# Transfers of the linear stage issued by the sync engine, and the perceiver's context keys and values made in the routing stage

### What is the reference?

```python
x = x + linear_attention(norm(x))                 # across the batch axis, 16 heads of queries
x = x + cross_attention(norm(x), ctx)             # keys, values = ctx @ Wk + bk, ctx @ Wv + bv
x = x + experts(norm(x))                          # top-1 of 8, relu, hidden 1024
x = x + window_attention(norm(x))                 # causal, window 64
# the perceiver
xn = layernorm(ctx, ln_x_g, ln_x_b)               # depends on ctx alone
ln = layernorm(norm(x), ln_l_g, ln_l_b)
kv = concatenate([xn @ Wkv.T, ln @ Wlkv.T], axis=1)
q  = ln @ Wq.T
k, v = kv[..., :INNER], kv[..., INNER:]           # 4 heads of 64
attn = softmax(where(mask, rmsnorm(q) * SCALE @ rmsnorm(k).T, -big))
x = x + (attn @ v) @ Wo.T + bo
x = x + routed_ffn(x)                             # one of 8 experts per sequence
```

### Which lines change?

In the linear stage the sync engine issues the context's loads and stores, each expert weight (1 MB) is issued in a pipeline step of its own instead of all at once, and the query projection no longer waits for the copies of the turned context. The cross attention loads the raw context, computes its statistics beside those of the latents, normalises it on GpSimd and stores it (`cn_dram`). The routing stage loads it again, turns and projects two items before its loop and the others behind it, and stores the projected keys and values (`pair_dram`). The perceiver loads those, 256 KB an item, and drops its own normalisation, transposes, copies and projection of the context.

```diff
 # linear_attention, sync
+            for step in range(N + 4):
+                if 2 <= step < N + 2:
+                    n, slot = step - 2, step % 2
+                    sp.wait_ge(values_copied, n + 1)
+                    sp.dma_start(k.ctx_t_dram[n], ctx_t[:, slot]).then_inc(kept[slot], 16)
+                    sp.dma_start(k.values_dram[n], values[:, slot]).then_inc(kept[slot], 16)
+                    expert_weights(n)
+                if 1 <= step < N - 1:
+                    n, slot = step - 1, (step - 1) % 2
+                    sp.wait_ge(xt_ready, n + 1)
+                    sp.dma_start(token[:, slot, :], k.ctx_tok[n + 2]).then_inc(token_loaded[slot], 16)
+                if step >= 4:
+                    n = step - 4
+                    sp.wait_ge(x1_ready, n + 1)
+                    sp.dma_start(k.x1_dram[n * P:(n + 1) * P, :], row(k.x, n)).then_inc(stored, 16)
 # linear_attention, scalar
-                    nc.scalar.copy(xn_t[:, s, :], p_xt[:, 0:D])
+                    nc.scalar.copy(xn_t[:, s, :], p_xt[:, 0:D]).then_inc(xt_copied, 1)
...
-                    nc.scalar.copy(ctx_t[0:C - P, s, 1, :], p_xt[0:C - P, D + P:2 * D]).then_inc(xt_copied, 1)
-                    if not isinstance(st.pair, int) or n + 2 <= N:
-                        act.dma_start(token[:, s, :], ...).then_inc(token_loaded[s], 16)
+                    nc.scalar.copy(ctx_t[0:C - P, s, 1, :], p_xt[0:C - P, D + P:2 * D]).then_inc(ctx_copied, 1)
 # softmax_attention(k, 0): vector, then gpsimd
-                    nc.vector.bn_stats(stats[:], row(k.x, n)).then_inc(ln, 1)
+                    t = nc.vector.bn_stats(stats[:, 0, :], row(k.x, n))
+                    if cross:
+                        dve.wait_ge(token_loaded[s], 16 * (st.use(0) + 1))
+                        t = nc.vector.bn_stats(stats[:, 1, :], token[:, s, :])
+                    t.then_inc(ln, 1)
...
+                        nc.gpsimd.tensor_scalar(cn[:, n % 2, :], token[:, n % 2, :], mv[:, 1, 0:1], rstd[:, 1:2],
+                                                ALU.subtract, ALU.mult).then_inc(cn_ready, 1)
 # route, sync
+            for b in range(2):
+                sp.dma_start(cn[:, b, :], k.cn_dram[b]).then_inc(cn_loaded[b], 16)
+            for b in range(N):
+                if 1 <= b < N - 1:
+                    sp.wait_ge(ct_ready, b)
+                    sp.dma_start(cn[:, (b + 1) % 2, :], k.cn_dram[b + 1]).then_inc(cn_loaded[(b + 1) % 2], 16)
+                sp.wait_ge(pair_copied, b + 1)
+                sp.dma_start(k.pair_dram[b], pair[:, b % 2, :]).then_inc(kept[b % 2], 16)
 # route, scalar
+            def context_copied(b):
+                act.wait_ge(ct_ready, b + 1)
+                after(act, pair_ready, b - 1)
+                for i, rows in enumerate((P, C - P)):
+                    t = nc.scalar.activation(c_t[0:rows, b % 2, i, :], p_ct[0:rows, i * P:(i + 1) * P], ACT.Identity,
+                                             bias=k.col("xb", i, rows), scale=k.col("xg", i, rows))
+                t.then_inc(ct_copied, 1)
+            def projected_copied(b):
+                act.wait_ge(pair_ready, b + 1)
+                after(act, kept[b % 2], 16 * (b // 2))
+                nc.scalar.copy(pair[:, b % 2, :], p_pair[b % 2][:]).then_inc(pair_copied, 1)
+            context_copied(0); context_copied(1); projected_copied(0)
...
+            for b in range(2, N):
+                context_copied(b)
+                projected_copied(b - 1)
+            projected_copied(N - 1)
 # route, tensor
+            def context_turned(b):
+                after(pe, ct_copied, b)
+                pe.wait_ge(cn_loaded[b % 2], 16 * (b // 2 + 1))
+                nc.tensor.transpose(p_ct[:, 0:P], cn[:, b % 2, 0:P], k.const("ident"))
+                nc.tensor.transpose(p_ct[0:C - P, P:2 * P], cn[:, b % 2, P:C], k.const("ident")).then_inc(ct_ready, 1)
+            def context_projected(b):
+                pe.wait_ge(ct_copied, b + 1)
+                after(pe, pair_copied, b - 1)
+                for i, rows in enumerate((P, C - P)):
+                    t = nc.tensor.matmul(p_pair[b % 2][:], c_t[0:rows, b % 2, i, :], k.wc[0:rows, i, :], start=i == 0,
+                                         stop=i == KD - 1)
+                t.then_inc(pair_ready, 1)
+            context_turned(0); context_turned(1); context_projected(0)
             for n in range(N + 1):                 # turned, gated and ranked, as before
...
+            for b in range(2, N):
+                context_turned(b)
+                context_projected(b - 1)
+            context_projected(N - 1)
 # perceiver: sync, scalar, vector, tensor
+                    sp.wait_ge(qk_ready, n - 1)
+                    sp.dma_start(pair[:, s, :], k.pair_dram[...]).then_inc(pair_loaded[s], 16)
...
-                    act.wait_ge(proj_ready, 3 * n + 3)
-                    square_of(2, p_c)
+                    square_of(2, pair[:, st.slot(1)])   # ahead of the squares of p_q and p_l
...
-                    t = nc.vector.bn_stats(stats[:, 2, :], token[:, s, :])
...
-                    project(p_c[:], 2, wc)
```

More of the change, by code:

```diff
@@ L198, in decoder @@
     k.x1_dram = nc.dram_tensor("x1_by_sequence", (B * S, D), F32).ap()
+    k.cn_dram = nc.dram_tensor("context_normalised", (B, P, C), F32).ap()
+    k.pair_dram = nc.dram_tensor("context_keys_values", (B, P, 2 * D), F32).ap()
     k.ctx_t_dram = nc.dram_tensor("context_turned", (B, P, KD, P), F32).ap()
@@ L236, in decoder @@
             linear_attention(k, x_seq, cols, bias, expert_bias, consts, consts16)
+            k.wc = first.enter_context(nc.sbuf_tensor("wc", [P, KD, 2 * D], F32))
             softmax_attention(k, 0)
@@ L298, in linear_attention @@
         token, ctx_t, values = sb("token", [P, 2, C]), sb("ctx_t", [P, 2, KD, P]), sb("values", [P, 2, H, 32])
+        ctx_copied = sem("ctx_copied")
         xv_loaded, token_loaded = sem("xv_loaded"), [sem("token0"), sem("token1")]
@@ L337, in _, with expert_weights @@
             sp.dma_start(k.b1[:], k.b1_in.rearrange("p (e j) -> p e j", e=E)).then_inc(k.loaded["ffn"], 16)
-            for e in range(E):
-                sp.dma_start(k.w1[:, e], w["w1"][e].rearrange("(c p) n -> p c n", p=P)).then_inc(k.loaded["ffn"], 16)
-                sp.dma_start(k.w2[:, e], w["w2"][e].rearrange("(c p) n -> p c n", p=P)).then_inc(k.loaded["ffn"], 16)
+            def expert_weights(i):
+                t, name = ((k.w1, "w1"), (k.w2, "w2"))[i % 2]
+                sp.dma_start(t[:, i // 2], w[name][i // 2].rearrange("(c p) n -> p c n", p=P)).then_inc(
+                    k.loaded["ffn"], 16)
             sp.dma_start(k.wg[:], w["gate"].rearrange("(c p) n -> p c n", p=P)).then_inc(k.loaded["wg"], 16)
-            with sp.Fori(0, N) as n:
-                hold(sp, x1_ready, n + 1)
-                sp.dma_start(k.x1_dram[bass.ds(n * P, P), :], row(k.x, n)).then_inc(stored, 16)
+            for step in range(N + 4):
[13 more added lines that the diff above has]
+                    sp.dma_start(k.x1_dram[n * P:(n + 1) * P, :], row(k.x, n)).then_inc(stored, 16)
+            sp.wait_ge(kept[0], 32 * (N // 2))
+            sp.wait_ge(kept[1], 32 * (N // 2))
             sp.wait_ge(stored, 16 * N)
@@ L617, in work @@
                         pe.wait_ge(xv_loaded, 32)
+                    pe.wait_ge(ctx_copied, n + 1)
                     for i, rows in enumerate((P, C - P)):
@@ L642, in softmax_attention @@
         if cross:
-            ctx_t = sb("ctx_t", [P, 2, KD, P])
+            ctx_t, token = sb("ctx_t", [P, 2, KD, P]), sb("token", [P, 2, C])
+            cn = sb("cn", [P, 2, C])
         else:
@@ L669, in softmax_attention @@
         moe_loaded = [sem("moe0"), sem("moe1")]
+        token_loaded, cn_ready = [sem("token0"), sem("token1")], sem("cn_ready")
+        cn_kept = [sem("cn_kept0"), sem("cn_kept1")]
         ctx_loaded, values_loaded = [sem("ctx0"), sem("ctx1")], [sem("values0"), sem("values1")]
@@ L703, in _ @@
                             sp.dma_start(ctx_t[:, slot], k.ctx_t_dram[slot]).then_inc(ctx_loaded[slot], 16)
+                            sp.dma_start(token[:, slot, :], k.ctx_tok[slot]).then_inc(token_loaded[slot], 16)
+                sp.dma_start(k.wc[:, 0, :], w["pc"][0:P, :]).then_inc(k.loaded["wc"], 16)
+                sp.dma_start(k.wc[0:C - P, 1, :], w["pc"][P:C, :]).then_inc(k.loaded["wc"], 16)
             else:
@@ L716, in work @@
                     n, s = st.n(0), st.slot(0)
+                    sp.wait_ge(cn_ready, n - 1)
+                    sp.dma_start(token[:, s, :], k.ctx_tok[bass.ds(n, 1)].rearrange("a s c -> (a s) c")).then_inc(
+                        token_loaded[s], 16)
                     sp.wait_ge(k_ready, n - 1)
@@ L719, in work @@
                         ctx_loaded[s], 16)
+                if st.has(1):
+                    n, s = st.n(1), st.slot(1)
+                    sp.wait_ge(cn_ready, n + 1)
```

(110 more changed lines are left out.)

36 lines of the change are left out of this document (7 added, 29 removed).

### Where does the old version spend its time?

The page is one execution under the profiler, slowest core; times in us unless marked ns, Lnnn a source line. Parts: engine busy times, 40 slices in busy tenths (PEclk is TensorE's granted clock), DMA queues, the critical chain, the costliest instruction groups (busy, mean ns, idle before and its releaser), DMA issues. The chain is left out here.

```text
span 1009.8 us, 23025 instructions
## 1 busy us (share of the span) xinstructions
PE 867.0 (86%) x7603; PEld 651.7 (65%) x7604; DVE 594.8 (59%) x1498; ACT 381.5 (38%) x1108; POOL 308.0 (31%) x463
## 2 busy tenths in 40 slices
PE   3888886699999584999999499999984799999985
PEld 1444443588888474999999377777862456666663
DVE  2688887456666453343433168778762467777762
ACT  1343443144444210212122024343431367776752
POOL 2455544433110151000000252323103354544321
PEclk9899998599999856999999789999996799999996
DMA  6796121797211011111102410000000000000000
GB/s 202 263 384 241 63 69 53 246 343 275 66 43 38 1 53 53 38 36 36 36 34 70 133 36 12 17 12 10 1 2 16 9 9 9 19 19 18 14 14 31
DMA packets 48426, 76.38 MB, mean 76 GB/s; under 512 B 5796, under 2 KB 34628, under 8 KB 48232
## 3 DMA queue, kind: packets, MB, share of 16 engines
q1 hardware_dynamic: 33224, 41.64, 12.5%
q0 software_dynamic: 6992, 23.99, 6.8%
q10 hardware_dynamic: 8144, 9.89, 2.9%
HBM read 43.11 MB, written 32.39 MB: 75 GB/s over the span
## 5 line engine op out<-in xcount | busy, mean ns | idle before, releaser
L785 ACT ACTIVATE a_prob<-a_p_s 128x512 f32<-128x512 f32 x128 | 70.3, 612 | 53.8 <-PE a_p_s L1052 53.8
L1419 PEld LDWEIGHTS e_p_h<-e_xs_t,e_w_now 128*128 128x128 f32 x736 | 88.0, 196 | 2.0 <-issue 0.9
L856 DVE TENSOR_REDUCE a_smax<-a_p_s 128x4 f32<-128x512 f32 x128 | 79.5, 683 | 16.1 <-PE a_p_s L977 15.8
L1419 PE MATMUL e_p_h<-e_xs_t,e_w_now 128*128 128x128 f32 x736 | 88.2, 279 | 0.5 <-issue 0.5
L1405 PE MATMUL e_p_y<-w,e_hidden_t 128*128 x368 | 83.2, 379 | 0.0
L1405 PEld LDWEIGHTS e_p_y<-w,e_hidden_t 128*128 128x128 f32 x368 | 68.1, 190 | 8.6
L1357 DVE TENSOR_SCALAR e_hidden_t<-e_p_h,e_b_now 128x128 f32<-128x128 f32 x92 | 25.9, 343 | 75.2 <-PE e_p_h L1419 75.2
L1341 ACT ACTIVATE e_hidden_t<-e_p_h,e_b_now 128x128 f32<-128x128 f32 x92 | 26.3, 368 | 112.3 <-PE e_p_h L1419 112.3
L559 PE MATMUL l_p_q<-l_wq,l_xn_t 128*128 128x512 f32 x128 | 66.1, 643 | 0.0
L1323 POOL DMA_DIRECT2D experts_output<-e_y x23 | 12.5, 544 | 168.6 <-DVE e_y L1375 168.6
L171 POOL TENSOR_SCALAR a_rstd<-a_mv 128x1 f32<-128x1 f32 x32 | 6.1, 190 | 168.3 <-DVE a_mv L879 168.2
(11 more groups left out here) (279 smaller groups left out, 2086.7 us busy)
## 6 DMA issues: line engine op xcount, KB each, us to landing
w<-in_w_w SPq DMA_DIRECT2D x16, 1024.0 KB, 13.6
tokens_by_expert<-a_zero POOLq DMA_DIRECT2D x16, 1024.0 KB, 9.7
context_values<-l_values ACTq DMA_DIRECT2D x16, 256.0 KB, 2.2
a_v<-context_values SPq DMA_DIRECT2D x16, 256.0 KB, 2.7
e_xs<-tokens_by_expert SPq DMA_DIRECT2D x23, 128.0 KB, 2.0
experts_output<-e_y POOLq DMA_DIRECT2D x23, 128.0 KB, 2.0
x<-in_x_seq SPq DMA_DIRECT2D x4, 512.0 KB, 5.8
context_turned<-l_ctx_t ACTq DMA_DIRECT2D x16, 128.0 KB, 1.9
```

The lines of the kernel that those rows point to most:

```text
L785: nc.scalar.activation(prob[:, i, :], p_s[i][:], ACT.Exp).then_inc(exp_ready, 1)
L856: nc.vector.tensor_reduce(smax[:, i, 0:4], halves(p_s[i][:]), AX.X, ALU.max).then_inc(max_ready, 1)
L1419: t = nc.tensor.matmul(o, w1_now[:, s, i, j * P:(j + 1) * P], xs_t[:, i, :], start=i == 0, stop=i == KD - 1)
```

### What were the times without the change?

| what | value |
|---|---|
| median of three runs | 1005.37 us (1003.69 to 1006.86) |
| profiled execution | 1011.5 us, span 1009.8 us |
| TensorE busy | 867.0 us, 86% |
| VectorE busy | 594.8 us, 59% |
| ScalarE busy | 381.5 us, 38% |
| GpSimd busy | 308.0 us, 31% |
| perceiver's context projection (L1813, 128x512, x64) | 30.5 us busy, 598 ns each |
| ScalarE copy of 128x512 from PSUM (L809, x32) | 18.7 us busy, 585 ns each |
| first expert product's wait for its tokens (L1393) | 15.3 us |

### What did the forecast say?

The prediction took the routing stage's serial load loop to decide: 1005 + 101 (routing) - 19 (perceiver) - 5 (linear stage) + 6 (cross attention) = 1088 us. It forecast 1086 us, range 1060 to 1108.

### Faster or slower?

Slower: a run takes 8.7% more time than it did.

| kernel | median | lowest to highest |
|---|---|---|
| before | 1006.12 us | 1003.69 to 1011.21 |
| changed | 1094.62 us | 1090.0 to 1102.37 |

The ratio is 1.0867, with a 95% interval of 1.082 to 1.0913: the changed kernel is slower by 88.5 us. The profiled execution of the changed kernel spans 1092.3 us, against 1009.8 us before; that one of before ran longer than its kernel's median, so the two spans lie 82.5 us apart.

A forecast was written before the change was run, and what follows sets the result against it.

The forecast's parts named there:

- The length of a turn: Routing loop: each item pays transposes, products, copy, two issues and landing in series, about 7.6 us at the low clock.
- The end of the stage: End of routing: two last projections, a copy and a store take 10 us, so routing ends near 489 us.
- The clock: Routing loop: TensorE idles over 3 us a turn, so the granted clock should stay at the lower level, 0.53 around it.
- a clock that rises: Routing loop: if the clock rises there, an item takes 5.8 us and the kernel is near 1064 us.
- The rival that ends faster: Routing: load outside the loop, TensorE paces 2.2 us an item, stage plus 28 us, kernel about 1000 us; faster given 3%.
- The perceiver: Perceiver: each step loses a projection and two transposes, of which 1.2 us is gained, 19 us over 16 steps.
- The linear stage: Linear attention: the query projection no longer waits for two context copies, a gain of 5 us.
- The cross attention: Cross attention: added statistics on VectorE ahead of its maxima cost 6 us.
- the routing: Routing stage: thirteen turns of 99 us plus the end make it end near 489 us instead of 388, plus 101 us.

### Why the prediction held, and where it missed

The forecast was 1086 us, within 1060 to 1108, and slower with 96%; the measured time is 1094.6 us, against 1006.1 us before. The time grew by 88.5 us between the medians and by 82.5 us between the two profiled executions; the prediction's terms add up to 83 us, 1088 us in all. That the sum comes so close is in part luck: four terms missed by 2.5 to 4.9 us each, in both directions.

**The main cause.** Context keys and values were moved into the routing stage, and there they form a serial loop over a load. Sync issues the load of item b+2 only after the projected pair of item b was copied, and TensorE turns item b+2 only when it has landed. Each item therefore pays the products, the copy, two issues and the landing one after another. A turn took 7.6 to 7.9 us, thirteen of them 100.8 us (379.11 to 479.91 us), and the routing stage went from 43.0 to 147.8 us. With the load issued one item earlier, ahead of Sync's wait for the pair, and the same work, the kernel took 1030.6 us instead of 1094.6 us. In that run's profile the thirteen turns took 45.7 us, 55 us less: a turn without the wait of 3.4 us is about 44 us of it over thirteen turns, and the other 11 us came from the clock, which rose in the later turns. The Trainium skill, "DMA: Bandwidth & Descriptors", section "Rules for kernel authors", has the rule: issue the transfer early, compute, and wait for it late. The trace agrees: these two kernels differ by 64 us, and only in when that load is issued.

**The length of a turn.** Said: about 7.6 us with the clock low, from doubled products and transposes, a copy of 0.6 us, two issues and a landing of 2 us. Measured: 7.75 us on average; four products 3.92 us, two transposes 0.45 us, copy 0.58 us, the store's issue 0.34 us, and from the load's issue (0.43 us of it) to its landing 2.3 us. The step held; the landing was 0.3 us longer than assumed. The end of the stage, from the last transposes to the experts' first load, was put at 10 us and took 13.1 us; the thirteen turns took 100.8 us instead of 99 us, and the stage grew by 104.8 us where 101 us were said.

**The clock.** Said: the loop leaves TensorE idle for over 3 us a turn, so the clock should stay low. Measured: idle for 3.3 to 3.5 us in each turn, granted clock 0.50 from 379 to 488 us. With twelve products added in that wait the clock was 1.00 and a turn 5.5 to 5.8 us, as the prediction's 5.8 us for the upper level had it, and the kernel took 1064.8 us, on the prediction's 1064 us for a clock that rises. So of each 7.75 us turn about 2.1 us were the clock's, and the rest is the loop at full speed. The Trainium skill, "TensorE: Matmul & The Clock Gate", section "HAM oscillation — how this bites in real kernels", describes a loop in which the wait for a transfer drops the clock in every tile. The trace agrees that such waits and the low level go together (0.50 with the waits open, 1.00 with them filled), but here the clock did not swing: it was low already when the loop began and never left that level. That the idle time alone kept it there is not shown: with the load issued early TensorE was busy for 21.6 of 22 us and the granted clock was still 0.50 until about 404 us.

**The rival that ends faster.** Said: with the load out of the loop TensorE paces it at 2.2 us an item, the stage grows by 28 us, and the time is about 1000 us. With the load issued one item earlier the stage grew by 45.9 us and the time was 1030.6 us, still 1.7% slower than the kernel before. The direction was right and the size too good. The first items went at 4.33 us under the low clock, which the rival had left out, and the later ones at 2.25 to 3.44 us: the load still stands behind the copy and the store of the pair before it in Sync's queue, and TensorE waited for it by 0.8 to 1.1 us in every other item. So that run does not take the load quite out of the loop, and one that does was not made. Issuing the load one item earlier does not by itself make this change pay.

**The perceiver.** Said: a step loses 1.2 of the 1.9 us of TensorE work, since the chain of squares, norms and exponentials stays; 19 us in all. Measured: 12.17 us became 11.12 us in the step shown, the fifteen steps between the first and the last item's transposes shrank from 184.2 us (768.4 to 952.6) to 165.6 us (870.3 to 1035.9), 1.2 us each, and the stage by 21.5 us. The step held. TensorE, which had no wait in that step before, now waits 0.54 us for VectorE's shifted logits, which VectorE computes behind its reduction of the squares. That fits the chain that was named; whether its norms and exponentials also set the pace was not tested.

**The linear stage.** Said: 5 us. Measured: 9.9 us between the profiles, and 10.5 us with this part of the change alone in the kernel before (999.4 against 1009.9 us). This is the term that was sized worst, by half. The wait of the query projection fell from 1.14 and 1.29 us to 0.46 and 0.63 us a step. In the step that starts at 71.67 us before and at 71.32 us in the changed kernel, the projection came 0.68 us sooner: 0.32 us since it no longer waits for the two context copies, which is what the prediction counted (16 times that is its 5 us), and 0.36 us since ScalarE's copy of the turned latents starts sooner, 0.66 instead of 1.02 us behind the transposes. Before, that copy started 0.09 us after the issue of ScalarE's second store had ended; that these issues held it up is read from the rows, not tested apart. A step went from 9.20 to 8.44 us, on average over eight steps. Sixteen such steps would give 12 us; one new wait, of 4.54 us for the first context load that Sync issued (at 33.61 us, behind loads of weights), took part of it back.

**The cross attention.** Said: plus 6 us, from statistics ahead of the maxima. Measured: plus 8.6 us. A steady step grew from 9.0 to 9.25 us, about 3 us in all. The rest lies in the stage's start, where VectorE waited for the raw context four times, 11.1 us together, with a landing of up to 10.6 us (3.5 us in the median), while GpSimd's sixteen fills of 1 MB were under way. That these fills are what delayed the loads was not tested. The direction held; the statistics, if they are what lengthened the steady steps, explain a third of the size.

The errors of the four terms nearly cancel, by luck: the linear stage and the perceiver gave 7.4 us more and the cross attention and the routing took 6.4 us more than said. With the loop left out, and the keys and values of fourteen items with it, the kernel took 1001.4 us against 1009.3 us: the rest of the change, its longer cross attention included, is a gain of 0.8%, and the loop turns it into a loss.

### What carries over to other kernels?

Work moved into an idle stretch is worth its place only if it can run there at the engine's own pace: write down, for one item, what each step waits for, and see whether a transfer's whole trip lies between one item's last product and the next one's first. An in-order queue that waits for the result of one item before it issues the input of the next puts that trip into the loop, and an earlier issue can be worth more than the work that was moved: 64 us here, where the perceiver gave back 21.5 us. In a stage that runs at the low clock a product takes twice as long (four of 128x512 took 3.92 us here, and 2.08 us once the clock was up), so price such work at the clock of the stage that it goes to, not at that of the stage it comes from.

### What did the runs show of the hardware?

- With the load issued early, TensorE went from product to product without a wait from 379.5 us on, in the window from 379 to 401 us busy for 21.6 of 22 us with 128x512 float32 products and transposes, and the granted clock stayed at 0.50 until about 404 us. In the run with twelve bf16 products of 128x512 added behind the first projection of the loop, it was 0.50 up to 384 us, and 1.00 as soon as those twelve (5.30 us) were done. Why it rose so much later in the one than in the other stays open.
- More work made the kernel faster: 156 added products, and 30 us less, since with them the granted clock was 1.00 over the loop instead of 0.50, and a turn 5.5 to 5.8 us instead of 7.6 to 7.9 us.
- The expert weights, 1 MB each, landed in a median of 13.6 us when all were issued together, and in 5.7 us at one per step, with 16 MB of them moved in both.
